# The front's two long subtractions of rounding remainders, cut into three instructions on VectorE and four on GpSimd

## What was changed

`low` subtracts two slices (128x1024) at a time, in three instructions; `low0` subtracts one slice (128x512) at a time, in four. The semaphores are raised by the last instruction of each, as before.

```diff
             def low(g, h, j):
 
                 dve.wait_ge(x_hi_ready, g)
-                x = xin[h][SPLIT][:, :, :].rearrange("p k n -> p (k n)")
+                x = xin[h][SPLIT]
...
-                dve.tensor_tensor(x_lo[:, :, :].rearrange("p k n -> p (k n)"), x,
-                                  x_hi[:, :, :].rearrange("p k n -> p (k n)").bitcast(F32), ALU.subtract)
+                for k in range(0, KC, 2):
+                    dve.tensor_tensor(x_lo[:, k:k + 2, :].rearrange("p k n -> p (k n)"),
+                                      x[:, k:k + 2, :].rearrange("p k n -> p (k n)"),
+                                      x_hi[:, k:k + 2, :].rearrange("p k n -> p (k n)").bitcast(F32), ALU.subtract)
                 dve.tensor_tensor(rest[half[1 - h], :], xrest[h][:, :], rest[half[h], :].bitcast(F32),
                                   ALU.subtract).then_inc(split, 1)
...
             def low0(g, h):
 
                 pool.wait_ge(x_hi0_ready, g - FIRST + 1)
-                pool.tensor_tensor(x_lo0[:, :, :].rearrange("p k n -> p (k n)"),
-                                  xin[h][0][:, 0:KS, :].rearrange("p k n -> p (k n)"),
-                                  x_hi0[:, :, :].rearrange("p k n -> p (k n)").bitcast(F32), ALU.subtract)\
-                    .then_inc(split0, 1)
+                for k in range(KS):
+                    ins = pool.tensor_tensor(x_lo0[:, k, :], xin[h][0][:, k, :], x_hi0[:, k, :].bitcast(F32),
+                                             ALU.subtract)
+                ins.then_inc(split0, 1)
```

## The program it belongs to

```python
patches = patches.transpose(0, 2, 4, 1, 3, 5).reshape(B, N_PATCHES * N_PATCHES, IN_D)
tokens = jnp.einsum('bpi,hi->bph', patches, W) + b
...
h = h + _L0_attn_ref(_layernorm(h, axis=-1), L0_attn_Wk, ...)
h = h + _L0_ffn_ref(_layernorm(h, axis=-1), L0_ffn_expert_sel, L0_ffn_keys, L0_ffn_values)
h = h + _L1_attn_ref(_layernorm(h, axis=-1), L1_attn_k)
h = h + _L1_ffn_ref(_layernorm(h, axis=-1), L1_ffn_router_w, ...)
```

## Where the time went without the edit

| what | value |
|---|---|
| median of 3 runs | 1129.32 us (1128.59 to 1130.37) |
| the profiled execution, its own time | 1130.73 us |
| span of the profiled execution | 1129.0 us |
| busy: TensorE matmul (PE) | 921.8 us (82%) |
| busy: VectorE (DVE) | 862.9 us (76%) |
| busy: GpSimd (POOL) | 675.0 us (60%) |
| busy: ScalarE (ACT) | 502.0 us (44%) |
| chain that ended last | PE 38%, DVE 24%, DMA 12%, issue 10% |

### One profiled run, no edit

One profiled execution on the slowest core, in us unless ns is written; L12 is line 12 of the kernel. 1 busy time (PEld: TensorE's weight loads), 2 busy tenths in 40 slices (PEclk: granted clock), 3 DMA queues, 4 the chain that ended last, 5 costly groups with the idle time before them and its releaser, 6 DMA issues.

```text
span 1129.0 us, 21764 instructions
## 1 busy us (share of the span) xinstructions
PE 921.8 (82%) x6072; PEld 775.0 (69%) x6072; DVE 862.9 (76%) x3342; ACT 502.0 (44%) x1341; POOL 675.0 (60%) x622
## 2 busy tenths in 40 slices
PE   6999999999999975476676775766648999999992
PEld 2666677767766654365565764666648999999992
DVE  0588988889888984566677985999765777888883
ACT  1355555544455432111113543666524655666650
POOL 1026676766666643467777667777774555555552
PEclk9999999999999986578888986777759999999996
DMA  9956655666655023367779954565357888889876
GB/s 373 358 184 215 231 194 195 209 231 218 220 201 194 24 59 105 104 204 205 210 227 321 299 185 170 172 228 172 112 179 239 288 272 282 270 286 337 282 259 225
DMA packets 118666, 246.59 MB, mean 218 GB/s; under 512 B 20914, under 2 KB 85936, under 8 KB 112400
## 3 DMA queue, kind: packets, MB, share of 16 engines
q1 hardware_dynamic: 78016, 191.53, 50.6%
q0 software_dynamic: 18592, 34.68, 9.1%
q10 hardware_dynamic: 21936, 18.98, 5.4%
HBM read 201.68 MB, written 45.43 MB: 219 GB/s over the span
## 4 chain that ended last, share of the span: by engine, by line
PE 38%; DVE 24%; DMA 12%; issue 10%; SPq 6%; ACT 5%; POOL 4%; ACTq 1%; DVEq 0%; POOLq 0%
PE ps L961 8%; PE ps L939 5%; DMA xin<-lists_L 4%; PE ps L742 4%; DMA results_L<-xin 3%; PE ps L809 3%; POOL lists_L L2083 3%; PE ps L793 3%; SPq L602 2%; SPq L604 2%; SPq L595 2%; PE ps L735 2%; PE ps L781 2%; DVE idx L1604 2%; PE ps L759 2%
## 5 line engine op out<-in xcount | busy, mean ns | idle before, releaser
L2083 POOL DMA_INDIRECT lists_L<-rows,slots x250 | 281.5, 1126 | 175.4 <-issue 173.1
L2111 POOL DMA_INDIRECT results_L<-xin x145 | 145.1, 1001 | 118.6 <-DVE xin L1878 90.0
L2111 POOL DMA_INDIRECT results_L<-xin,place x146 | 144.0, 987 | 63.8 <-issue 37.6
L742 PE MATMUL ps<-xin,w_emb 128*128 128x512 f32 x292 | 137.8, 608 | 9.7 <-DMA w_emb<-in_w_main 8.2
L961 PE MATMUL ps<-xin,QK 128*128 128x128 f32 x838 | 115.1, 289 | 2.8 <-DVE xin L1878 2.5
L961 PEld LDWEIGHTS ps<-xin,QK 128*128 128x128 f32 x838 | 107.9, 204 | 4.4 <-issue 4.3
L1283 ACT ACTIVATE QK<-ps,xin 128x256 f32<-128x256 f32 x164 | 64.3, 475 | 81.0 <-PE ps L939 81.0
L918 PE MATMUL ps<-ident,xin 128*128 128x128 f32 x291 | 65.8, 308 | 42.0 <-DMA xin<-lists_L 40.4
L2092 POOL TENSOR_TENSOR x_lo<-xin,x_hi 128x2048 fp32r<-128x2048 f32 x13 | 60.2, 4629 | 63.3 <-ACT x_hi L1130 63.0
L742 PEld LDWEIGHTS ps<-xin,w_emb 128*128 128x128 f32 x292 | 52.7, 194 | 58.9 <-issue 48.3
L1852 DVE TENSOR_SCALAR xin<-xin 128x128 f32<-128x128 f32 x291 | 92.1, 364 | 0.6
(11 more groups left out here) (313 smaller groups left out, 2429.0 us busy)
## 6 DMA issues: line engine op xcount, KB each, us to landing
xin<-in_x_main SPq DMA_DIRECT2D x48, 1536.0 KB, 6.6
xin<-in_w_L SPq DMA_DIRECT2D x81, 578.0 KB
xin<-in_w_L SPq DMA_DIRECT2D x98, 128.0 KB
xin<-lists_L SPq DMA_DIRECT2D x64, 132.0 KB
xin<-in_w_L ACTq DMA_DIRECT2D x65, 128.0 KB
xin<-in_difference SPq DMA_DIRECT2D x13, 640.0 KB
xin<-in_distance SPq DMA_DIRECT2D x13, 640.0 KB
x_hi<-results_L SPq DMA_DIRECT2D x11, 640.0 KB, 5.8
```

The lines of the kernel that those rows point to most:

```text
L742: mm = pe.matmul(psE[h], w_emb[:, k, :], xin[h][c][:, n, :], start=(k == 0), stop=False, skip_group_check=True)
L2083: pool.indirect_dma_start(out=lists[l.name], out_offset=bass.IndirectOffsetOnAxis(ap=slots_of(l, g, h)[:, t, k:k + 1], axis=0), in_=buf[:, ...
L2111: pool.indirect_dma_start(out=results[l.name], out_offset=bass.IndirectOffsetOnAxis(ap=where, axis=0), in_=yblk[u][:, q, :], in_offset=Non ...
```

## Forecast, written ahead of the run

The prediction took TensorE to bound the front, with 6.92 us idle to win; about two thirds back, 4.5 us, gave 1129.3 - 4.5 = 1124.8 us, VectorE's added starts being absorbed. The range was 1120.0 to 1129.8 us.

## On the chip

New time over old: 1.0073, so slower.

The changed kernel takes 1137.83 us (median of 10 runs, 1135.48 to 1145.77) against 1129.97 us for the kernel before beside it (10 runs, 1126.23 to 1133.00). The ratio is 1.0073, with a 95% interval of 1.0050 to 1.0096: slower by 0.7%. The profiled execution took 1135.31 us, with a span of 1133.5 us.

What follows compares the result with a forecast made beforehand.

Steps and rivals of the forecast that it cites:

- With shorter instructions each engine gets in at a boundary.: GpSimd's and VectorE's subtractions in the front: cut up, they let the other engine in; hold from 1.8 to under 1 us.
- TensorE bounds the front, and its wait hangs on the comparisons.: Front, 60 to 390 us: TensorE busy 323.08 of 330 us; it waits 0.24 us in L837 for the comparisons' sum.
- the 6.92 us of TensorE's idle time: Front, 60 to 390 us: all that can be won there, about 0.53 us in each of 13 steps; two thirds expected back.
- roughly 1.2 us each: VectorE's two one-hot comparisons: each held by at most about one quarter of GpSimd's 4.66 us subtraction.
- A free comparison of 0.233 us: VectorE's one-hot comparison at its shortest, so about 1.8 of its 2.24 us was taken as a hold by GpSimd.
- GpSimd finishes its scatters up to 2 us earlier.: Scatters under VectorE's long subtraction: up to 2 us earlier, so GpSimd's subtraction should end about 0.8 us earlier.
- VectorE's extra starts, 0.3 us: Two added instruction starts per group on VectorE, estimated at 0.3 us, absorbed by its 0.50 us wait before L1514.
- The other side: Extra GpSimd instructions cost some 0.5 us each; 13 steps lose about 0.3 us each, giving 1133 us; slower: chance 0.07.
- The size: Whole kernel: 4.5 us gained in the front and kept to the end; over 0.2% faster with chance 0.68.

## Afterwards

### Why the prediction was wrong

The main cause: GpSimd's subtraction in four back-to-back instructions (its row) takes 5.08 us instead of 4.66, and still holds VectorE's one-hot comparison until the last of them ends, in 12 of 13 steps. A step of the front is as long as a ring of GpSimd and VectorE that has no slack: the subtraction, 5.38 us in which VectorE ends the held comparisons and works out the slots of the scatters, ten scatters, and at once the next subtraction. At about 200 us the ring took 4.66 + 5.38 + 15.30 + 0.02 = 25.36 us before and 25.94 us in the changed kernel, and TensorE stands idle for the difference. With GpSimd's subtraction alone in four pieces the kernel took 1135.97 us against 1131.21; with one slice less for GpSimd to subtract, and so a row of 3.81 us and a ring of 24.83, it took 1125.47.

- **"With shorter instructions each engine gets in at a boundary."** This is the step that failed. The first comparison took 2.51 us in one step and 2.82 in the next, over one and over two boundaries of GpSimd's pieces, and ended about 0.18 us after the last piece, as it had after the single instruction. Only in the first of the 13 steps did it get in at a boundary (0.58 us), and there the second comparison was held by the last piece. I had taken the hold for one that ends with an instruction; the trace of before, with only one instruction in the row, could not tell that from one that ends with the row. With GpSimd made to pause between the pieces the comparison did get in at the first boundary it met (0.33 and 0.41 us in two steps).
- **TensorE bounds the front, and its wait hangs on the comparisons.** The second half is right: the wait for their sum is what grew (from no line for the matmul array to 5.8 us in 11 steps), and it vanished with the shorter row. The first half is not. TensorE was busy 98% of the time, but the ring above, which it is not in, set the step: with GpSimd's subtraction alone cut, which makes the row 0.41 us longer, the step took 25.77 us for 25.36, and with VectorE's alone, which makes the scatters 0.14 us longer, 25.48. TensorE was close behind: with a step of 24.83 us it was idle for 3.04 of 330 us. So the 6.92 us of TensorE's idle time were no limit either; with the row of 3.81 us the front became 7.6 us shorter (355.1 us for 362.7).
- **A hold of "roughly 1.2 us each".** Too small a count, even where boundaries open. Three VectorE instructions in a row, each with two inputs in SBUF, stand between the indices and TensorE: two comparisons and their sum. With pauses the second comparison was held for 1.43 us and the sum took 1.24 us instead of 0.24, and the chain still ended with the row. The forecast had left out the sum.
- **A free comparison of 0.233 us.** A misreading: this is the shortest run of the smaller form, 128x80, which runs behind the front. The front's 104x160 takes 0.31 us at its shortest. The hold before was 2.00 - 0.31 = 1.7 us instead of 1.8, which changes nothing else.
- **"GpSimd finishes its scatters up to 2 us earlier."** Wrong for the same reason: the scatter under VectorE's subtraction took 3.50 us instead of 3.35.
- **VectorE's extra starts, 0.3 us.** No row gave this figure; measured 0.14 us (3.49 for 3.35). VectorE's wait of 0.50 us behind them did take them in (it is 0.34 now), but they had a second way to the end that the forecast didn't follow: the scatter, and behind it GpSimd's subtraction, come 0.15 us later. With VectorE's subtraction alone in three pieces the kernel took 1131.80 us against 1131.21 (ratio 1.0005, 0.9986 to 1.0023), and the ring 25.48 us.
- **The other side.** The forecast's way to a slower kernel, GpSimd's extra instruction starts, is close to what happened, but by another path. They cost (5.08 - 4.66)/3 = 0.14 us each, not 0.5, a figure that no row gave, and it isn't the embedding that waits for its remainders but the routing that waits for the comparison.
- **The size.** 0.42 us from GpSimd and 0.15 us from VectorE make 0.57 us per step, against 25.94 - 25.36 = 0.58 us. Over the front, 362.7 us long before, this came to 5.7 us. The medians differ by 7.9 us, with an interval of 5.7 to 10.8 us; in the two profiled executions nothing was lost behind the front, as their spans differ by 4.5 us and their fronts by 5.7. The rest of the medians' difference can't be placed from these runs. With GpSimd's subtraction alone cut the front grew by 3.8 us, with VectorE's alone by 1.1, together 4.9. With VectorE's three pieces alone, one step took 24.77 us instead of 25.48, because a scatter was not held to the end of the pieces; with these 0.7 us put back, which is an estimate, the two make 5.6.

The Trainium skill, page "SBUF — State Buffer", section "Who interferes with whom", says that a VectorE instruction with two SBUF inputs contends with a GpSimd instruction that reads SBUF. The Trainium skill, in the section "SBUF: two separate sides" of the page "SBUF — State Buffer", says that the one that starts first gets the shared ports for its whole instruction. The traces agree as to who is held: the comparison, with two SBUF inputs, is; the index searches ahead of it, which run inside GpSimd's row, keep their 0.18 us. As to how long, "the whole instruction" fits the single subtraction and the pieces with pauses; with four pieces back to back the measurement differs in 12 of 13 steps, and decides: the hold was that of the row.

### What to carry to other kernels

Don't count on a door for another engine when you cut a long instruction and the pieces follow each other without a pause: here it opened in 1 of 13 steps. Look at whether the held instruction ends with a piece or with the last one. What helps is less work in the holding row. Where boundaries do open, count how many instructions of the waiting chain can each be caught once.

The busiest engine need not be the one that sets the step. TensorE was busy 98% of the steady front, and yet the step was that of a ring through GpSimd, whose share of the whole run is 60%. The sign of it was in the trace of before: GpSimd's next subtraction started 0.02 us after its last scatter, and the scatters waited for a chain that the subtraction itself held. On such a ring the price of extra instruction starts (0.14 us each here) enters the step whole.

### What was not expected of the hardware

- Back-to-back GpSimd subtractions of 1.29 us each held a two-input VectorE instruction as one in 12 of 13 steps, for up to 2.85 us, to the end of the row. In the first step it got in at a boundary, and why is open. A semaphore wait between the pieces, which made the row 0.33 to 0.54 us longer (5.38 for 5.05 and 5.62 for 5.08), was enough to let it in; part of the longer row is a piece that was itself held by the comparison (1.49 us for 1.29).
- The same is seen the other way round: a GpSimd scatter that takes 0.99 us by itself took 3.50 us under three back-to-back VectorE subtractions of 1.22 us, and did not get out at their boundaries. With only VectorE's subtraction cut, there was one step in which it did (1.04 us).
